# Causal mask of the row maxima carried by 26 more rows of the score products in two attention layers

## The chip, the cores and the metric

One core of a Trainium2 chip runs the whole program in one launch. The metric is device time in microseconds (us). TensorE (PE) multiplies, VectorE (DVE) reduces and copies, ScalarE (ACT) takes exponentials, GpSimd (POOL) masks probabilities, and SyncE (SP) issues nearly all transfers (DMAs). PE loads a weight tile (PEld) and streams the other operand past it; its clock stands at one of two levels, 1.2 or 2.4 GHz, and a granted clock of 1.00 in the rows below is the upper one.

## What is computed

A network of four layers on 8 x 512 tokens of width 256: two convolution layers, then two layers of attention, each followed by a mixture of experts. The change touches the two attentions, layers 2 and 3. Cut to what matters (layer 3 also turns q and k by a rotary embedding and weighs the result by gates):

```
qkv = hidden_states @ W_qkv                       # 16 query heads, 4 key heads, 16 wide
scores = jnp.einsum('bgrqd,bgkd->bgrqk', qg, k) * SCALE
causal = jnp.triu(jnp.ones((s, s), dtype=bool), k=1)
scores = jnp.where(causal, jnp.finfo(scores.dtype).min, scores)
attn = jax.nn.softmax(scores, axis=-1)
out = jnp.einsum('bgrqk,bgkd->bgrqd', attn, v)
```

## The kernel before

Each layer runs in stages with a barrier between them: projection (`project_plain` in layer 2, `project_rotary` in layer 3), `attention`, `project_out`, then the experts. In `attention` the work is cut into 32 units, one for a batch element and a key head with its 4 query heads (`U = B * NKV`). The unit's q and k lie as bf16 parts in 96 partitions of `q[j]` and `k[j]`, four buffers deep: a score in nearly full precision is one product with a contraction over 96 rows.

For each unit the kernel does five things. **Maxima**: `max_bank` (L1288) makes scores with queries on the partitions, in banks of `ps_m`, and VectorE reduces them to row maxima (`reduce`, L1431; L1439, L1441, L1442 and L1444 by shape). A head's 512 x 512 scores are 4 blocks of queries; block `qb` needs `(qb + 1) * 128` keys, and only its last 128 keys need the causal mask. That mask is added by a second product onto these 128 columns: the identity times `causal16`, which holds -1e30 above the diagonal (L1299). Five sweeps of two halves (two PSUM banks each) cover the 16 blocks. **Tops**: PE transposes the maxima (`turn_tops`, L1324), VectorE splits them into two bf16 rows (`split_tops`, L1453 and L1455), and SP copies these to partitions 96 and 97 of the unit's q (`put_tops`, L1232). Rows 96 and 97 of k are -1. **Exponentials**: `exp_unit` (L1315) makes the scores again with keys on the partitions over 98 rows, so with the maximum taken off, in ten pieces of 512 columns, alternating between two banks of `ps_t`; ScalarE takes the exponential of each (L1398). **Mask and values**: POOL zeroes what is not causal (L1262), and PE multiplies by the values (`weigh_values`, L1339). **Output**: ScalarE copies the sums (`copy_out`, L1405), PE transposes them (`turn_out`, L1352), VectorE divides (`normalise`, L1464 and L1470).

The order is written by hand, one list for each engine, with semaphores between them. In its step for unit u, PE first turns the tops of unit u + 1. Then for n = 0 to 9 it makes one half bank of maxima for unit u + 2 and the n-th exponential piece of unit u; after n = 5 it turns the output of unit u - 2, after n = 9 it multiplies the values of unit u - 1 (`unit`, L1355). Three waits matter below:

```
if half == 0 ...: pe.wait_ge(m_reduced, u * SW + n - 1)   # L1293, the sweep before last is reduced
if not (first and n < 2): pe.wait_ge(exped, u * UN + n - 1)  # L1310, the piece before last is through ScalarE
pe.wait_ge(m_reduced, u * SW + SW)                        # L1321, turn_tops: the last sweep is reduced
```

ScalarE takes the ten exponentials of unit u, then waits for the values' product of unit u - 1 and copies it out. SP in each step waits until the exponential pieces of unit u - 1 are made, loads q and k of unit u + 3 with six DMAs (`load`, L1215), then puts the tops of unit u + 1. The last two units of a stage (30 and 31) run with no maxima beside them, since all are done. At the stage's start VectorE sets constants (rows 96 and 97 of k, the values' tail, `ident16`, `causal16`), and the maxima of units 0 and 1 are made with no exponentials beside them. `out_weights` (L1504) lists what is loaded during the projection's stage: the output weights and the 128 x 128 mask.

Of the kernel before, what the change touches and what calls it, by code (L numbers as in the profile page):

```python
# [17 lines left out]
BF16 = mybir.dt.bfloat16  # L18
# [7 lines left out]
P = 128  # L26
# [9 lines left out]
GR = NH // NKV  # L36
E = 8
# [11 lines left out]
def host_constants():  # L49

    q, k = np.arange(P)[:, None], np.arange(P)[None, :]
    inv = np.float32(1.0) / np.float32(10000.0) ** (np.arange(0, HD, 2, dtype=np.float32) / np.float32(HD))
# [9 lines left out]
        "c_causal": np.where(k > q, np.float32(-1e30), np.float32(0)).astype(np.float32),  # L62
# [1089 lines left out]

def attention(net, layer, weights, scratch, values, gates):
# [9 lines left out]
    out = net.head_rows()  # L1163

# [10 lines left out]
    with ExitStack() as ctx:  # L1175
        sb = lambda name, shape, dt=F32: net.sb(f"{tag}_{name}", shape, dt, ctx)
        sem = lambda name: net.sem(f"{tag}_{name}")
        q = [sb(f"q{j}", [P, GR, S], BF16) for j in range(4)]
        k = [sb(f"k{j}", [P, S], BF16) for j in range(4)]
        v = [sb(f"v{j}", [P, TB, 32]) for j in range(4)]  # L1180
        probs = [sb(f"probs{j}", [P, UN, S]) for j in range(2)]
        ident16 = sb("ident16", [P, P], BF16)
        causal16 = sb("causal16", [P, P], BF16)
# [9 lines left out]
        const_ready = sem("const_ready")  # L1193
# [18 lines left out]
        with nc.Block() as block:  # L1212
            @block.sync
            def _(sp):
# [10 lines left out]

                def put_tops(u, j, first):
                    sp.wait_ge(top_ready, u + 1)
                    net.go_on(sp)
                    if not first:
                        sp.wait_ge(t_scored, (u - 3) * UN)  # L1230
                    for a in range(2):
                        sp.dma_start(q[j][6 * HD + a:6 * HD + a + 1, :, :], top_rows[j % 2][:, a, :]  # L1232
                                     ).then_inc(tops_in[j], 16)
# [12 lines left out]
                for u in range(1, 5):  # L1246
                    sp.wait_ge(t_scored, u * UN)
                    load(u + 3, (u + 3) % 4)
                    put_tops(u + 1, (u + 1) % 4, u < 3)
# [7 lines left out]
            def _(pool):  # L1257
                pool.wait_ge(v_const, 12)
# [25 lines left out]
            def _(pe):  # L1284
                pe.wait_ge(const_ready, 2)
                pe.wait_ge(v_const, 12)

                def max_bank(u, j, n, half, first):  # L1288

                    if n == 0 and half == 0:  # L1290
                        pe.wait_ge(loaded[j], (u - j) * 24 + 96)
# [12 lines left out]
                def exp_unit(u, j, n, first):  # L1304
# [8 lines left out]
                    for head, kb, at in pieces[kind]:  # L1313
                        width = (TB - kb) * P
                        last = pe.matmul(bank[:, at:at + width], k[j][0:98, kb * P:(kb + 1) * P],  # L1315
                                         q[j][0:98, head, kb * P:S], start=True, stop=True)
# [103 lines left out]
            def _(dve):  # L1420
                for j in range(4):
                    dve.memset(k[j][96:98, :], -1.0).then_inc(v_const, 1)
                    dve.memset(v[j][:, :, :], 0.0).then_inc(v_const, 1)
                dve.wait_ge(v_const, 8)
# [79 lines left out]
def out_weights(net, layer, ctx):  # L1504
# [4 lines left out]
    ahead.causal = ahead.tile("causal", [P, P], net.dram["c_causal"])  # L1509
# [1528 lines left out]
def layer_block(net, layer, total, source=None):  # L3038
# [5 lines left out]
    with ExitStack() as ctx:  # L3044
# [5 lines left out]
        with ExitStack() as early:  # L3050
            net.hold_elements(tag, early)
            to_out = out_weights(net, layer, early)
            with ExitStack() as attended:
                values = net.sb(f"L{layer}_values", [P, B * NKV, TB, HD], F32, attended)
# [64 lines left out]
```

## Time and profile before

| what | us |
|---|---|
| median of 3 runs | 2206.77 (2205.72 to 2208.07) |
| the profiled execution, its own time | 2206.85 |
| its span in the trace | 2205.1 |
| layer 2: first maxima product to the last exponential's start | 303.2 to 587.2 |
| layer 3: the same | 1298.8 to 1581.0 |

The two attentions are thus some 566 us of 2205. The profiled execution's own time and the median differ by less than 0.1 us; between the span and its own time lie 1.75 us outside the program.

### The profile page before, as it was taken

How to read it: one execution, taken by the hardware profiler on the slowest of the kernel's cores; microseconds unless marked ns; L12 is line 12 of the kernel's file. 1: busy time of each engine (PE TensorE's matmuls, PEld its weight loads, DVE VectorE, ACT ScalarE, POOL GpSimd, SP SyncE). 2: the span in 40 equal slices, each digit the busy share in tenths (PEclk: the TensorE clock that was granted, in tenths of full speed). 3: DMA queues.
4: the chain of work that ended last, by engine and by line, in shares of the span. 5: the costliest groups of instructions: out<-in, count | busy, mean ns of one | idle time of the engine just before them, and what ended most of it. 6: DMA issues, size and time to landing. Idle time of an engine off the chain costs nothing. (4 is left out here: it accounts for less than half of the span.)

```text
span 2205.1 us, 42880 instructions
## 1 busy us (share of the span) xinstructions
PE 1972.7 (89%) x15216; PEld 1603.7 (73%) x15216; DVE 1519.8 (69%) x2943; ACT 1259.2 (57%) x2206; POOL 662.8 (30%) x656
## 2 busy tenths in 40 slices
PE   8898769999888999899995749999884799999997
PEld 7787336566567889899994326666463799999997
DVE  3435668888477767566665768888469677777775
ACT  4344437777534443455653527777530688888884
POOL 2020002323200000488871003323200355555553
PEclk9999979999988999999997969999987899999999
DMA  2000342222033000465654342222033677777783
GB/s 99 1 1 0 85 115 58 63 55 63 17 115 91 20 20 20 78 115 120 100 79 128 86 98 61 62 56 62 16 115 101 200 211 233 217 217 232 209 227 85
DMA packets 171833, 216.67 MB, mean 98 GB/s; under 512 B 33209, under 2 KB 146402, under 8 KB 171554
## 3 DMA queue, kind: packets, MB, share of 16 engines
q1 hardware_dynamic: 141346, 173.22, 25.7%
q0 software_dynamic: 30336, 41.44, 11.5%
q8 instruction: 94, 1.54, 0.3%
q14 instruction: 57, 0.47, 0.1%
HBM read 159.28 MB, written 54.79 MB: 97 GB/s over the span
## 5 line engine op out<-in xcount | busy, mean ns | idle before, releaser
L1398 ACT ACTIVATE L_attn_probs<-L_attn_ps_t 128x512 f32<-128x512 f32 x640 | 359.7, 597 | 77.1 <-PE L_attn_ps_t L1315 68.5
L1297 PE MATMUL L_attn_ps_m<-L_attn_k,L_attn_q 96*128 96x512 bf16 (+3 forms) x1024 | 275.8, 310 | 29.5 <-DMA L_attn_k<-L_k_parts 27.5
L1262 POOL TENSOR_SCALAR_AFFINE_SELECT L_attn_probs<-L_attn_probs 128x512 f32<-128x512 f32 x256 | 153.3, 635 | 411.4 <-ACT L_attn_probs L1398 411.4
L1315 PE MATMUL L_attn_ps_t<-L_attn_q,L_attn_k 98*128 98x512 bf16 (+3 forms) x1024 | 246.5, 302 | 5.6 <-ACT L_attn_probs L1398 4.3
L2581 POOL DMA_INDIRECT out<-L_experts_result,L_moe_give x78 | 161.8, 2074 | 209.0 <-DVE L_experts_result L2753 197.1
L1299 PE MATMUL L_attn_ps_m<-L_attn_causal,L_attn_ident 128*128 128x128 bf16 x1024 | 198.3, 225 | 0.0
L2599 PE MATMUL L_experts_ps_y<-L_experts_w_high,L_experts_hT_low 128*128 128x256 f32 x624 | 179.6, 288 | 0.0
L2599 PE MATMUL L_experts_ps_h<-L_experts_xT_high,L_experts_w_low 128*128 128x256 f32 x624 | 177.7, 285 | 0.0
L2600 PE MATMUL L_experts_ps_h<-L_experts_xT_high,L_experts_w_high 128*128 128x256 f32 x624 | 177.5, 284 | 0.0
L2601 PE MATMUL L_experts_ps_h<-L_experts_xT_low,L_experts_w_high 128*128 128x256 f32 x624 | 177.4, 284 | 0.0
L2601 PE MATMUL L_experts_ps_y<-L_experts_w_low,L_experts_hT_high 128*128 128x256 f32 x624 | 176.4, 283 | 0.0
L2600 PE MATMUL L_experts_ps_y<-L_experts_w_high,L_experts_hT_high 128*128 128x256 f32 x624 | 176.3, 283 | 0.0
L1439 DVE TENSOR_REDUCE L_attn_top<-L_attn_ps_m 128x2 f32<-128x1024 f32 x128 | 156.3, 1221 | 18.5 <-PE L_attn_ps_m L1299 17.5
L2687 ACT ACTIVATE L_experts_full<-L_experts_ps_h,L_staged_b 128x256 f32<-128x256 f32 x312 | 130.3, 469 | 67.3 <-PE L_experts_ps_h L2601 67.3
L1297 PEld LDWEIGHTS L_attn_ps_m<-L_attn_k,L_attn_q 96*128 96x128 bf16 x1024 | 102.3, 100 | 87.3 <-issue 33.2
L2264 POOL DMA_INDIRECT L_roomy_token<-L_moe_rows,L_moe_take x80 | 81.5, 1018 | 273.1 <-DVEq L2238 245.5
L2738 DVE TENSOR_TENSOR L_experts_hT_low<-L_experts_full,L_experts_hT_high 128x512 fp32r<-128x512 f32 x156 | 107.6, 691 | 67.2 <-ACT L_experts_hT_high L2692 67.2
L1339 PE MATMUL L_attn_ps_v<-L_attn_probs,L_attn_v 128*32 128x512 f32 (+3 forms) x2048 | 151.1, 436 | 0.0
L2851 POOL DMA_INDIRECT L_moe_total<-L_experts_result,L_moe_give x80 | 128.2, 1602 | 39.4 <-DVE L_experts_result L3019 26.2
L2569 POOL DMA_INDIRECT L_experts_token<-L_moe_rows,L_moe_take x78 | 90.0, 1154 | 153.9 <-POOLq L1836 130.4
L1441 DVE TENSOR_REDUCE L_attn_top<-L_attn_ps_m 128x2 f32<-128x768 f32 x128 | 122.1, 954 | 2.4 <-PE L_attn_ps_m L1299 2.1
L1339 PEld LDWEIGHTS L_attn_ps_v<-L_attn_probs,L_attn_v 128*32 128x32 f32 x2048 | 60.0, 109 | 87.3 <-issue 76.3
(442 smaller groups left out, 5700.1 us busy)
## 6 DMA issues: line engine op xcount, KB each, us to landing
L_staged_w<-L_ffn_w SPq DMA_DIRECT2D x78, 1024.0 KB, 7.2
L_attn_q<-L_q_parts SPq DMA_DIRECT2D x64, 192.0 KB
L_attn_q<-L_q_parts SPq DMA_DIRECT2D x64, 128.0 KB
L_moe_rows<-L_wo_normed SPq DMA_DIRECT2D x16, 512.0 KB, 2.9
L_q_parts<-L_qkv_q_parts SPq DMA_DIRECT2D x32, 192.0 KB, 3.0
L_q_parts<-L_qkv_parts SPq DMA_DIRECT2D x32, 192.0 KB, 3.4
conv_x_channels<-x SPq DMA_DIRECT2D x8, 512.0 KB, 7.2
L_attn_q<-L_q_parts SPq DMA_DIRECT2D x64, 64.0 KB
```

Source lines behind the costliest of these rows:

```text
L1262: return pool.affine_select(out=block, in_=block, compare_op=ALU.is_ge, fill=0.0, base=0, pattern=columns, channel_multiplier=-1)
L1297: pe.matmul(bank[:, at:at + width], q[j][0:96, head, qb * P:(qb + 1) * P], k[j][0:96, 0:width], start=True, stop=False)
L1299: last = pe.matmul(bank[:, at + width - P:at + width], ident16[:, :], causal16[:, :], start=False, stop=True)
L1315: last = pe.matmul(bank[:, at:at + width], k[j][0:98, kb * P:(kb + 1) * P], q[j][0:98, head, kb * P:S], start=True, stop=True)
L1339: last = pe.matmul(ps_v[32 * r:32 * r + 32, kb * P:S], v[j][:, kb, :], src, start=kb == 0, stop=kb == TB - 1, tile_position=(0, 32 * r))
L1398: act.activation(probs[j % 2][:, place[unit], :], ps_t[:, n % 2, :], ACT.Exp, scale=scale).then_inc(exped, 1)
L1439: last = dve.tensor_reduce(t[:, head:head + 2, 3], banks, AX.X, ALU.max)
L2581: pool.indirect_dma_start(out=total, out_offset=bass.IndirectOffsetOnAxis(ap=tables.give[:, t:t + 1], axis=0), in_=result[t % GIVEN][:, :] ...
L2599: pe.matmul(out, left_low, right_high, start=first, stop=False)
L2600: pe.matmul(out, left_high, right_high, start=False, stop=False)
L2601: return pe.matmul(out, left_high, right_low, start=False, stop=last)
L2687: act.activation(full[:, j, :], ps_h[:, j, :], ACT.Relu, bias=staged.b1[:, ds(e, 1), j]).then_inc(relu_done, 1)
```

## The change

The 128 x 128 mask, its identity and the second product go. In their place q and k get 26 more rows, 98 to 123, filled once with constants whose product lies between -1 and 0 where a key is allowed (-1 on the diagonal itself) and at or below -2^25 where it is not (queries in groups of 5: one row for each group, levels 25 powers of two apart). A block's scores are now one product over 96 rows for the `qb * 128` columns left of the diagonal block (none for `qb` = 0) and one over 124 rows for the 128 columns of the diagonal block. Since that one also runs over rows 96 and 97, these must hold zeros in q while the maxima are made: `clear_tops` is one more DMA behind each later load, from a zero pair of rows. `q` and `k` are allocated before the projection (`attention_operands`), so that the constants' eight DMAs run with the output weights' load there. VectorE's constants shrink to the values' tail.

```diff
+LEVELS, LEVEL_STEP = 5, 25
+MASK_ROWS = -(-P // LEVELS)
+TOP_ROW = 6 * HD
+MASKED = TOP_ROW + 2 + MASK_ROWS
...
+def attention_operands(net, layer, ahead, ctx):
...
+    for j in range(4):
+        ahead.load(ahead.q[j][TOP_ROW:MASKED, :, :], net.dram["c_query_mask"].bitcast(BF16))
+        ahead.load(ahead.k[j][TOP_ROW:MASKED, :], net.dram["c_key_mask"].bitcast(BF16))
...
+                def clear_tops(j):
+                    sp.dma_start(q[j][TOP_ROW:TOP_ROW + 2, :, :], query_mask[0:2, :, :]).then_inc(loaded[j], 16)
...
                         load(u + 3, (j + 3) % 4)
+                        clear_tops((j + 3) % 4)
                     put_tops(u + 1, (j + 1) % 4, False)
...
-                pe.wait_ge(const_ready, 2)
-                pe.wait_ge(v_const, 12)
+                pe.wait_ge(v_const, 8)
+                weights.wait(pe)
...
-                        pe.wait_ge(loaded[j], (u - j) * 24 + 96)
+                        pe.wait_ge(loaded[j], (u - j) * 28 + 96)
...
-                        width = (qb + 1) * P
-                        pe.matmul(bank[:, at:at + width], q[j][0:96, head, qb * P:(qb + 1) * P], k[j][0:96, 0:width],
-                                  start=True, stop=False)
-                        last = pe.matmul(bank[:, at + width - P:at + width], ident16[:, :], causal16[:, :],
-                                         start=False, stop=True)
+                        width = qb * P
+                        if qb:
+                            pe.matmul(bank[:, at:at + width], q[j][0:TOP_ROW, head, qb * P:(qb + 1) * P],
+                                      k[j][0:TOP_ROW, 0:width], start=True, stop=True)
+                        last = pe.matmul(bank[:, at + width:at + width + P],
+                                         q[j][0:MASKED, head, qb * P:(qb + 1) * P],
+                                         k[j][0:MASKED, width:width + P], start=True, stop=True)
...
-                    dve.memset(k[j][96:98, :], -1.0).then_inc(v_const, 1)
...
-                dve.tensor_copy(ident16[:, :], net.ident[:, :]).then_inc(const_ready, 1)
-                weights.wait(dve)
-                dve.tensor_copy(causal16[:, :], weights.causal[:, :]).then_inc(const_ready, 1)
```

On PE, the start of a step in layer 2's attention, from the transposed tops to the second half of sweep 1. Before (`L_attn_ps_m` is the maxima's PSUM, `L_attn_ps_t` that of the exponential pieces; the last numbers are partitions x columns):

```order
L1324 MATMUL L_attn_ps_o<-ident,L_attn_top 16x128
L1297 MATMUL L_attn_ps_m<-L_attn_k,L_attn_q 128x512
L1299 MATMUL L_attn_ps_m<-L_attn_causal,L_attn_ident 128x128
L1315 MATMUL L_attn_ps_t<-L_attn_q,L_attn_k 128x512
L1297 MATMUL L_attn_ps_m<-L_attn_k,L_attn_q 128x512
L1299 MATMUL L_attn_ps_m<-L_attn_causal,L_attn_ident 128x128
L1315 MATMUL L_attn_ps_t<-L_attn_q,L_attn_k 128x384
L1315 MATMUL L_attn_ps_t<-L_attn_q,L_attn_k 128x128
L1297 MATMUL L_attn_ps_m<-L_attn_k,L_attn_q 128x384
L1299 MATMUL L_attn_ps_m<-L_attn_causal,L_attn_ident 128x128
L1297 MATMUL L_attn_ps_m<-L_attn_k,L_attn_q 128x128
L1299 MATMUL L_attn_ps_m<-L_attn_causal,L_attn_ident 128x128
```

And the same place after the change:

```order
L1351 MATMUL L_attn_ps_o<-ident,L_attn_top 16x128
L1323 MATMUL L_attn_ps_m<-L_attn_k,L_attn_q 128x384
L1325 MATMUL L_attn_ps_m<-L_attn_k,L_attn_q 128x128
L1342 MATMUL L_attn_ps_t<-L_attn_q,L_attn_k 128x512
L1323 MATMUL L_attn_ps_m<-L_attn_k,L_attn_q 128x384
L1325 MATMUL L_attn_ps_m<-L_attn_k,L_attn_q 128x128
L1342 MATMUL L_attn_ps_t<-L_attn_q,L_attn_k 128x384
L1342 MATMUL L_attn_ps_t<-L_attn_q,L_attn_k 128x128
L1323 MATMUL L_attn_ps_m<-L_attn_k,L_attn_q 128x256
L1325 MATMUL L_attn_ps_m<-L_attn_k,L_attn_q 128x128 x2
```

A half bank of one full block goes from 512 + 128 columns to 384 + 128, and one of a 384-key and a 128-key block from four products with 768 columns to three with 512. The places of the exponential pieces between them stay.

On SP, one step of layer 2's attention ahead of its loop (`L_q_parts` and `L_k_parts` are the projection's results in HBM). Before:

```order
L1218 DMA L_attn_q<-L_q_parts 48x2048
L1218 DMA L_attn_q<-L_q_parts 32x2048
L1218 DMA L_attn_q<-L_q_parts 16x2048
L1222 DMA L_attn_k<-L_k_parts 48x1x512
L1222 DMA L_attn_k<-L_k_parts 32x1x512
L1222 DMA L_attn_k<-L_k_parts 16x512
L1232 DMA L_attn_q<-L_attn_top_rows 1x16x128 x2
```

And after:

```order
L1238 DMA L_attn_q<-L_q_parts 48x2048
L1238 DMA L_attn_q<-L_q_parts 32x2048
L1238 DMA L_attn_q<-L_q_parts 16x2048
L1242 DMA L_attn_k<-L_k_parts 48x1x512
L1242 DMA L_attn_k<-L_k_parts 32x1x512
L1242 DMA L_attn_k<-L_k_parts 16x512
L1247 DMA L_attn_q<-c_query_mask 2x2048
L1255 DMA L_attn_q<-L_attn_top_rows 1x16x128 x2
```

One small DMA is put between a unit's load and the tops of another unit that SP issues next.

## Rows read from the trace of the kernel before

**Rows 1.** The page: its span, and the mask products (count, busy, mean ns)

```profile
span 2205.1 us, 42880 instructions
...
L1299 PE MATMUL L_attn_ps_m<-L_attn_causal,L_attn_ident 128*128 128x128 bf16 x1024 | 198.3, 225 | 0.0
```

**Rows 2.** Windows (length, busy us by engine, granted clock): unit 30, a steady unit

```profile
574.60:582.30 7.70, 6.35 (x54) 2.54 (x52) 0.96 (x3) 5.92 (x12) 2.59 (x6) 1.00 0.01 3
400.00:408.45 8.45, 8.45 (x88) 5.14 (x87) 7.09 (x12) 6.22 (x12) 2.58 (x5) 1.00 0.23 59
```

**Rows 3.** Timeline of ScalarE (start, duration, line), steady unit 13 and the next start

```profile
431.00 3.48 ACT L1398 ACTIVATE L_attn_probs<-L_attn_ps_t 128x512 f32<-128x512 f32 x6
434.82 2.24 ACT L1398 ACTIVATE L_attn_probs<-L_attn_ps_t 128x512 f32<-128x512 f32 x4 [0.34 <-PE L_attn_ps_t L1315]
...
439.45 3.48 ACT L1398 ACTIVATE L_attn_probs<-L_attn_ps_t 128x512 f32<-128x512 f32 x6
```

**Rows 4.** The same view of units 30 and 31, without maxima beside them

```profile
574.63 5.47 ACT L1398 ACTIVATE L_attn_probs<-L_attn_ps_t 128x512 f32<-128x512 f32 x10
...
582.32 5.47 ACT L1398 ACTIVATE L_attn_probs<-L_attn_ps_t 128x512 f32<-128x512 f32 x10
```

**Rows 5.** Timeline of PE in unit 13's step (ends are modelled, starts are not)

```profile
430.19 0.28 PE L1324 MATMUL L_attn_ps_o<-ident,L_attn_top 128*16 128x128 f32 x1
...
433.69 0.60 PE L1352 MATMUL L_attn_ps_o<-ident,L_attn_oT 128*128 128x128 f32 x4
434.12 0.38 PE L1297 MATMUL L_attn_ps_m<-L_attn_k,L_attn_q 96*128 96x512 bf16 x1
...
434.40 0.38 PE L1315 MATMUL L_attn_ps_t<-L_attn_q,L_attn_k 98*128 98x384 bf16 x2
...
436.04 0.38 PE L1315 MATMUL L_attn_ps_t<-L_attn_q,L_attn_k 98*128 98x256 bf16 x2
436.35 2.36 PE L1339 MATMUL L_attn_ps_v<-L_attn_probs,L_attn_v 128*32 128x512 f32 x32
```

**Rows 6.** Timeline of VectorE in the same step: first and last reduction

```profile
431.28 1.23 DVE L1439 TENSOR_REDUCE L_attn_top<-L_attn_ps_m 128x2 f32<-128x1024 f32 x1
...
437.57 0.41 DVE L1442 TENSOR_REDUCE L_attn_top<-L_attn_ps_m 128x2 f32<-128x256 f32 x1
```

**Rows 7.** Timeline of VectorE at layer 2's attention start, before the first exponential

```profile
301.17 0.22 DVE L1429 CAST L_attn_causal<-L_out_weights_causal 128x128 bf16<-128x128 f32 x1
...
307.21 1.23 DVE L1444 TENSOR_REDUCE L_attn_top<-L_attn_ps_m 128x4 f32<-128x1024 f32 x1 [0.21 <-PE L_attn_ps_m L1299]
...
317.86 0.96 DVE L1441 TENSOR_REDUCE L_attn_top<-L_attn_ps_m 128x2 f32<-128x768 f32 x1 [0.42 <-PE L_attn_ps_m L1299]
```

**Rows 8.** Timeline of PE there: its first product and what it waited for

```profile
303.16 0.59 PE L1297 MATMUL L_attn_ps_m<-L_attn_k,L_attn_q 96*128 96x512 bf16 x1 [12.94 <-DMA L_attn_k<-L_k_parts]
```

**Rows 9.** DMA issues of the tops (count, KB, us to landing)

```profile
L_attn_q<-L_attn_top_rows SPq DMA_DIRECT2D x128, 4.0 KB, 1.9
```

**Rows 10.** Timeline of SP: unit 13's issues; the projections' last early load, first store

```profile
242.95 0.46 SPq L157 DMA_DIRECT2D L_out_weights_causal<-c_causal  x1
251.94 0.77 SPq L665 DMA_DIRECT2D L_q_parts<-L_qkv_q_parts  x1
...
438.14 2.27 SPq L1222 DMA_DIRECT2D L_attn_k<-L_k_parts  x3
440.64 1.19 SPq L1232 DMA_DIRECT2D L_attn_q<-L_attn_top_rows  x2
...
1193.77 0.71 SPq L157 DMA_DIRECT2D L_out_weights_causal<-c_causal  x1
1219.49 2.38 SPq L881 DMA_DIRECT2D L_q_parts<-L_qkv_parts  x4
```

**Rows 11.** Timeline of ScalarE in unit 0 of layer 2, at half clock

```profile
320.59 0.60 ACT L1398 ACTIVATE L_attn_probs<-L_attn_ps_t 128x512 f32<-128x512 f32 x1 [21.97 <-PE L_attn_ps_t L1315]
...
324.54 0.60 ACT L1398 ACTIVATE L_attn_probs<-L_attn_ps_t 128x512 f32<-128x512 f32 x1 [0.26 <-PE L_attn_ps_t L1315]
```

More of the change, by code:

```diff
@@ L51, in host_constants @@
     q, k = np.arange(P)[:, None], np.arange(P)[None, :]
+    level, group = np.arange(P) % LEVELS, np.arange(P) // LEVELS
+    row = np.arange(MASK_ROWS)[:, None]
+    query_mask = np.where(row == group, np.float32(2.0) ** (-LEVEL_STEP * level.astype(np.float32)), 0)
+    key_mask = -np.where(row <= group, np.float32(2.0) ** (
+        LEVEL_STEP * np.where(row == group, level, LEVELS).astype(np.float32)), 0)
+    query_mask = np.concatenate([np.zeros((2, P)), query_mask]).astype(np.float32)
+    key_mask = np.concatenate([np.full((2, P), -1), key_mask]).astype(np.float32)
+    bf16_bits = lambda a: (np.ascontiguousarray(a).view(np.uint32) >> 16).astype(np.uint16)
     inv = np.float32(1.0) / np.float32(10000.0) ** (np.arange(0, HD, 2, dtype=np.float32) / np.float32(HD))
@@ L61, in host_constants @@
             np.float32) / np.float32(T + N),
-        "c_causal": np.where(k > q, np.float32(-1e30), np.float32(0)).astype(np.float32),
+        "c_query_mask": np.tile(bf16_bits(query_mask), (1, GR * TB)).reshape(2 + MASK_ROWS, GR, S),
+        "c_key_mask": np.tile(bf16_bits(key_mask), (1, TB)),
         "c_rope": np.ascontiguousarray(rope.astype(np.float32)),
@@ L1150, in _ @@
                 take_low(N_OF - 1)
+def attention_operands(net, layer, ahead, ctx):
+    ahead.q = [net.sb(f"L{layer}_attn_q{j}", [P, GR, S], BF16, ctx) for j in range(4)]
+    ahead.k = [net.sb(f"L{layer}_attn_k{j}", [P, S], BF16, ctx) for j in range(4)]
+    for j in range(4):
+        ahead.load(ahead.q[j][TOP_ROW:MASKED, :, :], net.dram["c_query_mask"].bitcast(BF16))
+        ahead.load(ahead.k[j][TOP_ROW:MASKED, :], net.dram["c_key_mask"].bitcast(BF16))
 def attention(net, layer, weights, scratch, values, gates):
@@ L1163, in attention @@
     out = net.head_rows()
+    q, k = weights.q, weights.k
+    query_mask = net.dram["c_query_mask"].bitcast(BF16)
     order = [("A", 0), ("B", 0), ("A", 1), ("B", 1), ("C", 0), ("A", 2), ("B", 2), ("A", 3), ("B", 3), ("C", 2)]
@@ L1177, in attention @@
         sem = lambda name: net.sem(f"{tag}_{name}")
-        q = [sb(f"q{j}", [P, GR, S], BF16) for j in range(4)]
-        k = [sb(f"k{j}", [P, S], BF16) for j in range(4)]
         v = [sb(f"v{j}", [P, TB, 32]) for j in range(4)]
         probs = [sb(f"probs{j}", [P, UN, S]) for j in range(2)]
-        ident16 = sb("ident16", [P, P], BF16)
-        causal16 = sb("causal16", [P, P], BF16)
         top = [sb(f"top{j}", [P, GR, TB]) for j in range(2)]
@@ L1231, in put_tops @@
                     for a in range(2):
[L1232 removed]
+                        sp.dma_start(q[j][TOP_ROW + a:TOP_ROW + a + 1, :, :], top_rows[j % 2][:, a, :]
                                      ).then_inc(tops_in[j], 16)
@@ L1248, in _ @@
                     load(u + 3, (u + 3) % 4)
+                    clear_tops((u + 3) % 4)
                     put_tops(u + 1, (u + 1) % 4, u < 3)
@@ L1257, in _ @@
             def _(pool):
-                pool.wait_ge(v_const, 12)
+                pool.wait_ge(v_const, 8)
                 def keep_causal(block, columns):
@@ L1314, in exp_unit @@
                         width = (TB - kb) * P
-                        last = pe.matmul(bank[:, at:at + width], k[j][0:98, kb * P:(kb + 1) * P],
-                                         q[j][0:98, head, kb * P:S], start=True, stop=True)
+                        last = pe.matmul(bank[:, at:at + width], k[j][0:TOP_ROW + 2, kb * P:(kb + 1) * P],
+                                         q[j][0:TOP_ROW + 2, head, kb * P:S], start=True, stop=True)
                     last.then_inc(t_scored, 1)
@@ L1508, in out_weights @@
     ahead.w_in = ahead.tile("w_in", [P, KC, C], source.rearrange("(k p) c -> p k c", p=P))
-    ahead.causal = ahead.tile("causal", [P, P], net.dram["c_causal"])
     return ahead
@@ L3053, in layer_block @@
             with ExitStack() as attended:
+                attention_operands(net, layer, to_out, attended)
                 values = net.sb(f"L{layer}_values", [P, B * NKV, TB, HD], F32, attended)
```

3 lines of the change are left out of this document (1 added, 2 removed).

## The prediction

> **What bounds the kernel now.** The change touches the two attentions only, so I read the page for the sizes first and then one steady step of an attention, engine by engine, to see which wait ends last there. The page puts 1024 mask products at 198 us busy [rows 1]; that is a modelled duration of overlapping instructions, not a price. The windows show a steady step as 8.45 us long with PE busy for all 8.45, VectorE for 7.09, ScalarE for 6.22, at full clock; unit 30, which has no maxima beside it, takes 7.70 with PE at 6.35 [rows 2]. Read alone, the first of these rows says that PE bounds the step and that whatever leaves PE leaves the time.
>
> The Trainium skill ("Perfetto Trace Analysis", section "Identifying the Most-Contended Engine") says that matmul busy time is a poor measure, because pipelined instructions look otherwise in the trace than they are. By the busy share the sum would be minus 54 us, by the chain below about half of that; unit 30's length agrees with the rule, since taking all maxima away frees far more PE work than the 0.77 us by which that unit is shorter.
>
> So I looked at what repeats. Unit 13's ten exponentials start at 431.00 and the next unit's at 439.45: the step is 8.45 us. Six run without a pause, then ScalarE waits 0.34 us for PE, then four more, the last ending at 437.06 [rows 3]. In unit 30 the ten take 5.47 us from first start to last end, against 6.06 in unit 13, and the next unit starts 7.69 us after [rows 4]. On PE in unit 13 the tenth piece goes out at 436.04, the values' product starts at 436.35, and the next step begins 8.45 us after 430.19, directly behind it [rows 5]. That makes a ring: exponentials one to eight, the tenth piece (which needs the eighth exponential's bank), the values' product, the next step's first piece, its exponential. PE's mask products lengthen this ring only where ScalarE waits for PE. VectorE runs a ring of its own: its last reduction ends at 437.98, which is 7.79 us after the step began [rows 5, 6], and PE needs it only for the next step's first product. It has about 0.65 us to spare.
>
> **The change part by part.**
>
> *PE's mask products, removed.* From 434.12 to 434.40 PE issues a product of 512 columns and one of 128, 640 in 0.28 us [rows 5], so 128 columns cost 0.056 us and the 16 masks of a unit 0.90 us. The new products have as many columns as the old ones without the mask, and 28 instead of 32 weight loads. The 124 contraction rows cost nothing: the mask product had 128 and stood in that price.
>
> How much of 0.90 us shortens the ring? Its upper bound is unit 30, with no maxima at all: 8.45 - 7.69 = 0.76 us [rows 3, 4]. Its lower bound counts only the masks that stand right before a piece for which ScalarE waits in any case: one ahead of the first piece, one between the transposes at 433.69 and the seventh piece at 434.40, 0.11 us together. Between them I take the exponentials by themselves. Ten take 6.06 us with maxima and masks and 5.47 without both; of these 0.59 us, what stays is the product half bank that PE must still issue between its transposes and the seventh piece, 0.28 - 0.056 = 0.22 us. Everywhere else the half bank without its masks (0.22 us) and a piece (0.22) fit inside the 0.54 us that two neighbouring exponentials are apart in unit 30 ((5.47 - 0.60) / 9), so the pieces are again released by ScalarE's banks. That gives 0.37 us, and the mask ahead of the first piece 0.06: **0.43 us a unit**. The step becomes 8.02 us. Units 0 to 29 of each stage have maxima beside them: 60 x 0.43 = 25.8 us.
>
> *What is late next.* VectorE's ring of 7.79 us then has only some 0.2 us to spare, and PE will wait for a reduction at two or three places of a step. I price these waits at nothing, because the pieces behind them wait for ScalarE until about the same moment.
>
> *The stage's start.* There no exponentials run, PE is at half clock and VectorE waits for it, 0.21 us before one reduction and 0.42 before another [rows 7], with a second 0.21 in unit 1 and the two first reductions also held by masks. At half clock a mask costs twice 0.056, so these gaps close: 0.84 us, up to 1.3. The second stage runs partly at full clock, so I take 1.0 each, 2.0 us in all, with 0 as the other end.
>
> *VectorE's constants, fewer.* They end at 301.39 now [rows 7], but PE's first product comes at 303.16, released by the load of k [rows 8]. This cover stays: nothing won. Were the load gone, up to 1.8 us could be won.
>
> *The zero rows, one more DMA in a step.* SP spends 0.60 us on each of the tops' issues [rows 10], the nearest row; I take 0.60, between 0.4 and 0.95. It stands behind unit u + 3's load and ahead of the tops of unit u + 1. Now these go out from 440.64 to 441.83 and land 1.9 us later [rows 9, 10], at 443.7, and PE needs them with the next step's first piece, some 0.4 us ahead of the exponential due at 447.90 (439.45 + 8.45). A step shorter by 0.43 and an issue of 0.60 leave 2.8 us of the 3.8. The load itself, issued to 440.41, is needed at 447.1 (430.19 + 2 x 8.45), and with the zero rows behind it still has over 3 us. So nothing; each 0.1 us beyond that slack would cost 6 us over both stages.
>
> *The constants' eight DMAs.* In the first projection the early loads end at 243.41 and the first store is issued at 251.94; in the second at 1194.48 and 1219.49 [rows 10]. Eight issues of 0.4 to 0.7 us fit in both gaps, and one load (64 KB) goes. They carry 573 KB. Cost nothing; if they did delay stores, 1 to 3 us in each.
>
> *Sum.* 25.8 + 2.0 = 27.8 us. Against the profiled execution's own 2206.85 us (its span is 2205.1 [rows 1], the median of the runs 2206.77) this gives 2179 us.
>
> **The rivals.**
>
> *PE alone is the bound.* Then all 0.90 us go, 60 x 0.90 = 54 us and the 2 of the starts: 2151. For it: PE's 8.45 of 8.45. Against it: unit 30 and VectorE's ring end at 7.7 to 7.8 us, so a step can't lose more than 0.65 to 0.76; at that floor 2159 to 2166. Chance 0.08 for anything below 2168.
>
> *VectorE or ScalarE takes over at once.* PE, early now, waits for reductions in the middle of a step, and the delay is passed on to the pieces; or only the two exposed masks count. Then 0.11 to 0.25 us a unit, 7 to 15 us: 2190 to 2200. For it: VectorE is left 0.2 us. Against it: reductions also start sooner when their banks have no masks. Chance 0.14.
>
> *The clock falls, and the kernel is slower.* PE now pauses some 0.4 us in each step, spread over several short waits. Where PE's clock is halved, the first four intervals between exponentials take 3.95 us [rows 11] instead of about 2.3 ((3.48 - 0.60) x 4 / 5 [rows 3]): 1.6 us lost in one such stretch. If every second unit held one, 30 x 1.6 = 48 us would be lost and 26 won, 2229; it decides from about 17 of the 60 units on. Against it: unit 30 leaves PE idle for 1.35 of 7.70 us and its granted clock is 1.00 [rows 2]. Chance 0.05.
>
> The Trainium skill ("TensorE: Matmul & The Clock Gate", section "A second HAM failure mode: psum-queue depth-cycling") says that short pauses between groups of matmuls, as PE goes round its PSUM banks, can make the clock swing between its levels. By that rule this rival would come true; the trace disagrees in the one unit that already has such pauses.
>
> *The change doesn't do what it says:* the zero rows or the tops come late, PE waits at a step's start, and the 26 us are eaten. It needs 2.8 us more delay than rows 9 and 10 show. About 2207. Chance 0.03.
>
> **How the numbers follow.** Forecast 2179, chance 0.70, with 2170 to 2188 as its own range (0.28 to 0.58 us a unit, 0 to 2.6 us at the starts). The range of 2168 to 2196 adds part of the second rival and leaves out the first, the third and the fourth. About 0.2%, 4.4 us, is what a measurement of this kernel can tell from no change. Faster by more: the forecast, the first rival and most of the second, 0.90; within it: part of the second and of the fourth, 0.04; slower: the third and the rest, 0.06.
>
> **What would show it.** In the changed kernel's trace a steady unit's first exponentials stand 8.0 us apart; ten take about 5.7 us; ScalarE's pause before the seventh is still there, near 0.3 us; PE is no longer busy for the whole step and waits for both ScalarE and the reductions; the granted clock stays 1.00; no product waits for a load or for tops. I am wrong if the step is below 7.8 us (PE's masks counted in full), if it stays above 8.25 (VectorE took over), or if the clock or the projections changed.

## The result, and the profile after

| | before | after |
|---|---|---|
| median of runs, us | 2207.42 (2205.72 to 2212.97, 4 runs) | 2182.39 (2179.18 to 2184.57, 4 runs) |
| profiled execution, us | 2206.85 | 2183.09 |
| its span, us | 2205.1 | 2181.4 |

The ratio is 0.9879, with a 95% interval of 0.9864 to 0.9895: the change makes the kernel about 25 us faster by the medians, 23.8 by the two profiled executions. Repeated runs of one kernel spread over 4 to 10 us, so below I compare small effects by the steps inside the attentions, which repeat to 0.01 us from one kernel to another where nothing in them differs.

Windows of the kernel after, as in [rows 2] (length, busy us of PE, PEld, DVE, ACT and POOL, then granted clock, DMA share, GB/s): a steady step of layer 2, a stretch of the same length in layer 3, unit 30 of layer 2.

```profile
400.00:408.04 8.04, 8.02 (x83) 4.72 (x81) 7.02 (x12) 6.02 (x12) 2.58 (x6) 1.00 0.24 62
1400.00:1408.04 8.04, 8.02 (x83) 4.54 (x81) 7.07 (x13) 5.89 (x12) 2.58 (x5) 1.00 0.23 61
560.99:568.68 7.69, 6.31 (x54) 2.54 (x52) 0.95 (x3) 5.91 (x13) 2.58 (x6) 1.00 0.01 1
```

PE is still shown busy for nearly the whole step at full clock, although a tenth of its work is gone. ScalarE's timeline (start, duration, line, idle before and releaser) in unit 0, unit 13 and the start of unit 14, answering to [rows 11, 3]:

```profile
319.15 0.60 ACT L1425 ACTIVATE L_attn_probs<-L_attn_ps_t 128x512 f32<-128x512 f32 x1 [20.71 <-PE L_attn_ps_t L1342]
...
424.39 3.25 ACT L1425 ACTIVATE L_attn_probs<-L_attn_ps_t 128x512 f32<-128x512 f32 x6
427.92 2.17 ACT L1425 ACTIVATE L_attn_probs<-L_attn_ps_t 128x512 f32<-128x512 f32 x4 [0.28 <-PE L_attn_ps_t L1342]
...
432.43 3.25 ACT L1425 ACTIVATE L_attn_probs<-L_attn_ps_t 128x512 f32<-128x512 f32 x6
```

The step is 432.43 - 424.39 = 8.04 us (8.45 before), the ten exponentials take 427.92 + 2.17 - 424.39 = 5.70 (6.06 before), and the pause before the seventh is 0.28 (0.34 before). PE's timeline of the following step answers to [rows 5]:

```profile
434.88 0.60 PE L1379 MATMUL L_attn_ps_o<-ident,L_attn_oT 128*128 128x128 f32 x4
435.32 0.33 PE L1323 MATMUL L_attn_ps_m<-L_attn_k,L_attn_q 96*128 96x384 bf16 x1
435.48 0.22 PE L1325 MATMUL L_attn_ps_m<-L_attn_k,L_attn_q 124*128 124x128 bf16 x1
435.54 0.38 PE L1342 MATMUL L_attn_ps_t<-L_attn_q,L_attn_k 98*128 98x384 bf16 x2
...
437.10 0.39 PE L1342 MATMUL L_attn_ps_t<-L_attn_q,L_attn_k 98*128 98x256 bf16 x2
437.42 2.36 PE L1366 MATMUL L_attn_ps_v<-L_attn_probs,L_attn_v 128*32 128x512 f32 x32
439.71 0.28 PE L1351 MATMUL L_attn_ps_o<-ident,L_attn_top 128*16 128x128 f32 x1
```

The diagonal product (124 rows, mask included) stands where the mask product stood, and the half bank between transposes and seventh piece takes 435.54 - 435.32 = 0.22 us instead of 0.28. Tenth piece, values' product and the next step's first product still follow one another without a gap.

Where the time went, in the two profiled executions:

| stretch, us | before | after | difference |
|---|---|---|---|
| layer 2: first maxima product to first exponential | 17.43 | 15.70 | -1.73 |
| from there to the first exponential of unit 30 | 254.05 | 241.84 | -12.21 |
| from there to the attention's last output | 20.60 | 20.61 | 0.0 |
| layer 3: first maxima product to first exponential | 16.02 | 15.70 | -0.32 |
| from there to the first exponential of unit 30 | 253.62 | 242.42 | -11.20 |
| from there to the attention's last output | 20.81 | 23.47 | +2.66 |
| the rest of the program | 1622.55 | 1621.65 | -0.90 |

The sum is -23.7, the difference of the spans. The last row says nothing about the change: over the profiled executions of all fourteen kernels of this document the rest of the program takes 1618.6 to 1625.8 us. Layer 2's first maxima product of the kernel after, answering to [rows 8]:

```profile
303.45 0.48 PE L1323 MATMUL L_attn_ps_m<-L_attn_k,L_attn_q 96*128 96x384 bf16 x1 [13.27 <-DMA L_attn_k<-L_k_parts]
```

### The profile page after: what moved, and what is told of

It reads as the page before. It is cut to its first block and busy times, and to the rows that moved or that the text cites. A ratio compares the mean times of both kernels' runs of the same rounds, so it can differ in the third digit from the quotient of the medians.

```text
span 2181.4 us, 42426 instructions
## 1 busy us (share of the span) xinstructions
PE 1947.4 (89%) x14960; PEld 1579.8 (72%) x14960; DVE 1507.6 (69%) x2931; ACT 1246.3 (57%) x2206; POOL 663.9 (30%) x656
## 5 line engine op out<-in xcount | busy, mean ns | idle before, releaser
L1425 ACT ACTIVATE L_attn_probs<-L_attn_ps_t 128x512 f32<-128x512 f32 x640 | 347.6, 595 | 64.7 <-PE L_attn_ps_t L1342 61.6
L1323 PE MATMUL L_attn_ps_m<-L_attn_k,L_attn_q 96*128 96x384 bf16 (+2 forms) x768 | 205.5, 287 | 30.8 <-DMA L_attn_k<-L_k_parts 27.1
L1325 PE MATMUL L_attn_ps_m<-L_attn_k,L_attn_q 124*128 124x128 bf16 x1024 | 176.7, 227 | 0.0
L2873 POOL DMA_INDIRECT L_moe_total<-L_experts_result,L_moe_give x80 | 130.0, 1625 | 38.5 <-issue 23.8
L1323 PEld LDWEIGHTS L_attn_ps_m<-L_attn_k,L_attn_q 96*128 96x128 bf16 x768 | 75.9, 101 | 81.6 <-issue 30.4
```

The lines of the kernel that those rows point to most:

```text
L1323: pe.matmul(bank[:, at:at + width], q[j][0:TOP_ROW, head, qb * P:(qb + 1) * P], k[j][0:TOP_ROW, 0:width], start=True, stop=True)
L1325: last = pe.matmul(bank[:, at + width:at + width + P], q[j][0:MASKED, head, qb * P:(qb + 1) * P], k[j][0:MASKED, width:width + P], start=T ...
L1425: act.activation(probs[j % 2][:, place[unit], :], ps_t[:, n % 2, :], ACT.Exp, scale=scale).then_inc(exped, 1)
```

## Layer 3 and the tail

Two of these rows need a look, layer 3's steps and its tail. Layer 3's steps are not all 8.04: inside the loop of four units they run 8.17, 8.10, 8.04, 8.04, mean 8.085 over the 24 steps from unit 5 to unit 29 (8.040 in layer 2; 8.456 in both before). PE's waits (us in total, times, longest), first of the kernel before over 400 to 540 us (layer 2), then of the kernel after over 400 to 540 and over 1400 to 1540 (layer 3, only the line that differs and its neighbour):

```profile
PEld L_attn_ps_m L1297 <- DVE L_attn_top L1439: 3.8, 16, 0.2
```

```profile
PEld L_attn_ps_m L1323 <- DVE L_attn_top L1462: 4.6, 18, 0.3
PEld L_attn_ps_m L1323 <- DVE L_attn_top L1467: 3.9, 17, 0.2
PEld L_attn_ps_t L1342 <- ACT L_attn_probs L1425: 3.4, 18, 0.2
PEld L_attn_ps_o L1351 <- issue: 3.4, 17, 0.2
```

```profile
PEld L_attn_ps_o L1351 <- DVE L_attn_top L1465: 2.6, 13, 0.2
PEld L_attn_ps_o L1351 <- issue: 0.8, 4, 0.2
```

Before, PE waited once per unit for a reduction, 3.8 / 16 = 0.24 us. In layer 2 it now waits twice for a reduction and once for ScalarE, (4.6 + 3.9 + 3.4) / 18 = 0.66 us a unit. So of the masks' 0.90 us some 0.42 became a shorter step, and another 0.42 became waits of PE. Layer 3 has the same three waits (4.4, 4.2 and 3.3 us in 17 units), and there the turning of the tops (L1351), a step's first product, waits for VectorE's last reduction too, 13 times in 17 units; in layer 2 it never does. VectorE's timeline, a step of layer 2 and one of layer 3:

```profile
431.99 0.28 DVE L1476 CAST L_attn_top_rows<-L_attn_ps_o 16x128 bf16<-16x128 f32 x1 [0.73 <-PE L_attn_ps_o L1351]
...
436.12 0.25 DVE L1487 RECIPROCAL L_attn_inv<-L_attn_ps_o 128x16 f32<-128x16 f32 x1
436.52 0.42 DVE L1493 TENSOR_TENSOR L_moe_x_channels<-L_attn_ps_o,L_attn_inv 128x256 f32 x1
...
438.85 0.42 DVE L1465 TENSOR_REDUCE L_attn_top<-L_attn_ps_m 128x2 f32<-128x256 f32 x1
...
1396.86 0.28 DVE L1476 CAST L_attn_top_rows<-L_attn_ps_o 16x128 bf16<-16x128 f32 x1 [0.43 <-PE L_attn_ps_o L1351]
...
1400.99 0.25 DVE L1487 RECIPROCAL L_attn_inv<-L_attn_ps_o 128x16 f32<-128x16 f32 x1
1401.38 0.17 DVE L1490 TENSOR_TENSOR L_attn_inv<-L_attn_inv,L_gates 128x16 f32<-128x16 f32 x1
1401.71 0.42 DVE L1493 TENSOR_TENSOR L_moe_x_channels<-L_attn_ps_o,L_attn_inv 128x256 f32 x1
...
1404.05 0.41 DVE L1465 TENSOR_REDUCE L_attn_top<-L_attn_ps_m 128x2 f32<-128x256 f32 x1
1405.01 0.28 DVE L1476 CAST L_attn_top_rows<-L_attn_ps_o 16x128 bf16<-16x128 f32 x1 [0.55 <-PE L_attn_ps_o L1351]
```

From the cast to the end of the last reduction VectorE takes 7.28 us in layer 2 and 7.60 in layer 3. The difference is the multiply by the gates (L1490), which only layer 3 has: from reciprocal to output it is 0.72 us there against 0.40. In layer 2 the last reduction is over at 439.27 and PE's next step starts at 439.71: 0.44 between them. In layer 3 0.32 of this is gone: in its steady units PE's step starts only 0.05 to 0.14 us after the reduction's end (0.41 to 0.45 in layer 2), and in some units of each loop of four it starts late.

The tail: windows of PE at layer 3's end (length, PE busy, granted clock, DMA share, GB/s), the two units without maxima of before, then unit 30, unit 31 and the last outputs of after; below them PE's products by the values in units 30 and 31 of after.

```profile
1568.42:1576.11 7.69, 6.31 (x54) 1.00 0.01 1
1576.11:1583.80 7.69, 5.68 (x49) 1.00 0.01 2
```

```profile
1542.69:1550.38 7.69, 6.31 (x54) 1.00 0.02 3
1550.38:1558.00 7.62, 6.32 (x29) 0.68 0.00 0
1558.00:1566.20 8.20, 5.76 (x64) 0.88 0.00 0
```

```profile
1547.46 2.36 PE L1366 MATMUL L_attn_ps_v<-L_attn_probs,L_attn_v 128*32 128x512 f32 x32
...
1555.70 4.46 PE L1366 MATMUL L_attn_ps_v<-L_attn_probs,L_attn_v 128*32 128x512 f32 x32
```

After unit 30 the clock fell to its lower level (1.2 GHz) for a part of the tail, and one unit's product by the values took 4.46 us instead of 2.36. From unit 30's start to the end of the attention it was 23.5 us instead of 20.8. That is the 2.7 us.

## The experiments

Steps below are means over those 24 steps, layer 2 / layer 3, from the starts of the first exponentials; medians come from 4 or more runs each (one for the kernel without gates); the kernel before had 2207.4 to 2208.2 us beside them.

| kernel | step L2 / L3, us | median, us |
|---|---|---|
| before | 8.456 / 8.456 | 2207.42 |
| after | 8.040 / 8.085 | 2182.39 |
| three products, exposed | 8.207 / 8.207 | 2188.48 |
| three products, hidden | 8.040 / 8.093 | 2181.97 |
| before, two casts more | 8.456 / 8.511 | 2210.02 |
| after, two casts more | 8.065 / 8.317 | 2187.47 |
| before without masks | 8.027 / 8.075 | 2180.87 |
| before with the transfers | 8.457 / 8.457 | 2206.50 |
| after without gates | 8.040 / 8.040 | 2180.57 |
| gates on GpSimd | 8.040 / 8.040 | 2181.67 |
| transposes at 3, 4, 5, 6 | 7.935 / 8.115 | 2175.97 |
| transposes at 2, 4, 6, 6 | 7.883 / 8.056 | 2171.47 |
| the same, gates on GpSimd | 7.889 / 7.883 | 2172.83 |
| transposes at 2, 4, 6, 8, gates on GpSimd | 7.969 / 7.972 | 2172.78 |

### Is it PE's work, or PE's place in the ring?

Three idle products per unit were put ahead of the seventh piece (`n == 6`), or early in the unit (`n == 2`):

```diff
+                    for _ in range(more):
+                        pe.matmul(bank[:, 0:P], q[j][0:TOP_ROW, 0, 0:P], k[j][0:TOP_ROW, 0:P], start=True, stop=True)
                     for head, qb, at in sweeps[n][half]:
...
-                            max_bank(u + 2, (j + 2) % 4, n // 2, n % 2, False)
+                            max_bank(u + 2, (j + 2) % 4, n // 2, n % 2, False, 3 if n == 6 else 0)
```

> The changed kernel with three idle 128-column products per unit on TensorE, put between the turning of the outputs and the seventh piece, the place where the exponentials wait longest (0.87 us from the sixth to the seventh instead of 0.58). What is computed stays the same. A 128-column product with its weight load takes 0.056 us, so 0.17 us of TensorE work per unit. Theory 'ring' (exponentials one to eight, tenth piece, values' product, first piece): the place is on the ring, so layer 2's steady step goes from 8.04 to 8.21 us, the interval before the seventh exponential from 0.87 to 1.04, layer 3's mean step from 8.09 to about 8.22, the whole 60 units by +8 to +10 us, time about 2191 us. Rival 'TensorE alone is the bound': +0.17 us per unit too, +10 us, 2192 us. The two agree here; the next kernel tells them apart.

> The changed kernel with the same three idle 128-column products per unit on TensorE (0.17 us), now ahead of the third group of the row maxima's products, early in the unit, where TensorE waits about 0.18 us for an exponential to free the next bank. What is computed stays the same. Theory 'ring': the work lies beside the exponentials, the step stays 8.04 us in layer 2 and about 8.09 in layer 3, time 2182 us within 3, at most +0.03 us per unit. Rival 'TensorE alone is the bound': the place doesn't matter, 8.21 us per step, +10 us, 2192 us.

ScalarE's timeline, unit 13 and the next start, exposed and then hidden:

```profile
429.12 3.25 ACT L1427 ACTIVATE L_attn_probs<-L_attn_ps_t 128x512 f32<-128x512 f32 x6
432.82 2.17 ACT L1427 ACTIVATE L_attn_probs<-L_attn_ps_t 128x512 f32<-128x512 f32 x4 [0.44 <-PE L_attn_ps_t L1344]
...
437.33 3.25 ACT L1427 ACTIVATE L_attn_probs<-L_attn_ps_t 128x512 f32<-128x512 f32 x6
```

```profile
426.55 3.25 ACT L1427 ACTIVATE L_attn_probs<-L_attn_ps_t 128x512 f32<-128x512 f32 x6
430.08 2.17 ACT L1427 ACTIVATE L_attn_probs<-L_attn_ps_t 128x512 f32<-128x512 f32 x4 [0.28 <-PE L_attn_ps_t L1344]
...
434.59 3.26 ACT L1427 ACTIVATE L_attn_probs<-L_attn_ps_t 128x512 f32<-128x512 f32 x6
```

The same 0.17 us of PE work costs 0.167 a step in one place (the pause grows from 0.28 to 0.44) and nothing in the other. "PE alone is the bound" falls. It also shows the price of a product: 0.167 / 3 = 0.056 us, the prediction's. In layer 3 the exposed work costs 0.122: with it all steps of both layers are 8.21, so the waits for VectorE that made layer 3 uneven cost nothing there any more. From first exponential to unit 30 the two attentions of the exposed kernel take 8.5 us more than those of the kernel after (8 to 10 expected); its median is only 6.1 us higher.

### Is VectorE next?

Before the reciprocal, in the kernel before and in the one after:

```diff
+                    for a in range(2):
+                        dve.tensor_copy(spare[:, a, :], net.ident[:, :])
                     dve.reciprocal(inv[:, :, :], heads[:, :, :, HD]).then_inc(inv_step, 1)
```

> The kernel before with two idle 128 x 128 casts per unit on VectorE, ahead of the reciprocal of each unit's sums (some 0.3 to 0.45 us by the smallest casts of the same engine in the trace). What is computed stays the same. Theory 'TensorE's ring sets the step, VectorE has 0.65 us to spare (0.3 in layer 3, where the gates' multiply lies in its ring too)': layer 2's step stays 8.455 us, layer 3's grows by 0 to 0.15 us, time 2207 to 2212 us. Rival 'VectorE is already in the ring of the kernel before': +0.3 to 0.45 us in every unit, +18 to +27 us.

> The changed kernel with the same two idle casts per unit on VectorE (0.3 to 0.45 us). What is computed stays the same. Theory 'after the change VectorE's ring is next: 0.25 us to spare in layer 2, none in layer 3': layer 2's step goes from 8.04 to 8.1 to 8.3 us, layer 3's from 8.09 to 8.4 to 8.55, in all +10 to +22 us, time 2192 to 2204 us. Rival 'VectorE has as much to spare as before': steps unchanged, 2182 us within 3.

The casts cost VectorE less than I had assumed, 0.26 us from the first cast to the reciprocal (VectorE's timeline of the kernel after with casts, layer 3):

```profile
1404.60 0.35 DVE L1489 CAST L_attn_spare<-ident 128x128 bf16<-128x128 f32 x2
1404.86 0.25 DVE L1490 RECIPROCAL L_attn_inv<-L_attn_ps_o 128x16 f32<-128x16 f32 x1
```

In the kernel before the 0.26 us vanish in layer 2 and cost 0.055 a step in layer 3. After, they cost 0.025 and 0.232. So VectorE has over 0.2 us to spare in layer 2 even after the change, and none in layer 3; before, it was some 0.2 from the bound there. The theory holds in kind; its steps of 8.1 to 8.3 for layer 2 (8.065) and 8.4 to 8.55 for layer 3 (8.317) and its 2192 to 2204 us (2187.47) were too high, since the casts are cheaper.

That it is the gates was tried by leaving their multiply out (layer 3's output then lacks the gates), and by moving it to GpSimd, onto the finished block:

```diff
-                    if layer == 3:
-                        dve.tensor_tensor(inv[:, :, :], inv[:, :, :], gates[:, ds(u, 1), :, :].rearrange(
-                            "p u t h -> p (u t) h"), ALU.mult).then_inc(inv_step, 1)
...
+                def gate(u, j):
+                    pool.wait_ge(o_done, u + 1)
+                    block = out[:, ds(u - j, TB), j, :].rearrange("p t (h d) -> p t h d", h=GR)
+                    pool.tensor_tensor(block, block, gates[:, ds(u, 1), :, :].rearrange(
+                        "p u t h -> p (u t) h").unsqueeze(3).to_broadcast([P, TB, GR, HD]), ALU.mult)
```

> The changed kernel without VectorE's multiply of layer 3's inverse sums by the gates (one small operation per unit; it leaves the gates out of layer 3's attention). Theory 'in layer 3 VectorE's ring, longer by this multiply, sets a part of the steps': layer 3's steps lose the pattern 8.04, 8.17, 8.10, 8.04 and are all 8.04 us as in layer 2, the 25 steady steps together shorter by 1.1 us. Rival 'the pattern comes from TensorE's own loop or from a transfer': it stays.

> The changed kernel with layer 3's multiply by the gates taken from VectorE and given to GpSimd, which applies it to the finished output block (128 x 256) three units later. What is computed stays the same. GpSimd is busy 50.8 of 160 us in the steady stretch, so it has room. Theory 'VectorE's ring sets a part of layer 3's steps': layer 3's steps all become 8.04 us as in the kernel without the multiply, the 25 steady steps together 1.1 us shorter, time 2179 to 2183 us. Rival 'GpSimd's work slows VectorE or comes late at the values' product': layer 3's step 8.1 us or more.

Both give 8.040 in layer 3, every step alike. PE's waits of the kernel with gates on GpSimd (1400 to 1540 us) have lost the wait for VectorE ahead of the tops' turning, and GpSimd takes the multiply at 626 ns (busy us, mean ns, no idle time before):

```profile
PEld L_attn_ps_o L1362 <- issue: 3.4, 17, 0.2
```

```profile
L1293 POOL TENSOR_TENSOR L_moe_x_channels<-L_moe_x_channels,L_gates x17 | 10.6, 626 | 0.0
```

So the uneven steps of layer 3 are VectorE's gates. They cost 24 x 0.045 = 1.1 us in all, too little to show in a median.

### Is it the masks alone?

The kernel before without its mask products (the row maxima then run over keys that should not count), and the kernel before with all transfers of the change:

```diff
-                        pe.matmul(bank[:, at:at + width], q[j][0:96, head, qb * P:(qb + 1) * P], k[j][0:96, 0:width],
-                                  start=True, stop=False)
-                        last = pe.matmul(bank[:, at + width - P:at + width], ident16[:, :], causal16[:, :],
-                                         start=False, stop=True)
+                        last = pe.matmul(bank[:, at:at + width], q[j][0:96, head, qb * P:(qb + 1) * P],
+                                         k[j][0:96, 0:width], start=True, stop=True)
```

> The kernel before without its 16 causal mask products per unit, and with nothing else of the change: the score products stay whole, as in the kernel before, no constants come with the output weights, no clearing transfers are issued. What it leaves out is the mask inside the row maxima, so they run over keys that should not count. Theory: the gain comes from these 16 x 0.056 = 0.90 us of TensorE work per unit and from nothing else, so layer 2's steady step is 8.04 us as in the changed kernel, layer 3's mean 8.09, 2180 to 2185 us (some -25 us against the kernel before). Rival: cutting each product in two, the longer contraction or the added transfers of the change cost something or help; then the step here differs from 8.04 by over 0.02 us in one or the other direction.

> The kernel before with all of its computing, mask products included, and with the transfers of the change added: the eight loads of the masks with the output weights in the projection's stage, the operands' buffers allocated there, one clearing transfer per unit in the loads' queue, and without VectorE's four memsets of -1. Theory: all of these are hidden or fill idle time; steady step 8.455 us in both layers, time 2207 us within 2.5. Rival: the clearing transfer, issued ahead of the put of the next unit's maxima, delays that put (0.6 us of issue each); since the put's rows are needed by the next unit's pieces, a delay past the 2.8 us of slack would show as waits of TensorE at the first piece and a longer step.

Without masks the step is 8.027 us in layer 2, so the new way of masking costs 0.013 us a step against no mask at all: cutting products in two and the longer contraction are nearly free. With the transfers the step is 8.457 and the ratio to before 0.9994 (0.9985 to 1.0004). SP's timeline of the kernel after shows why (the zero rows, then the tops):

```profile
433.48 0.27 SPq L1247 DMA_DIRECT2D L_attn_q<-c_query_mask  x1
433.97 1.19 SPq L1255 DMA_DIRECT2D L_attn_q<-L_attn_top_rows  x2
```

The zero rows take 0.27 us of issue, not the 0.60 I took, and the tops behind them delay no step.

### Can the ring be made shorter still?

The pause before the seventh exponential holds four transposes. They were spread over the unit (`TURN_AT` gives, by the piece's index, which transposes follow it):

```diff
-    TURN_AT, WEIGH_AT = 5, {9: (0, 1, 2, 3)}
+    TURN_AT, WEIGH_AT = {2: (0,), 3: (1,), 4: (2,), 5: (3,)}, {9: (0, 1, 2, 3)}
```

> The changed kernel with the four transposes that turn the outputs no longer in one group between the sixth and the seventh piece, but one behind each of the third to sixth pieces. What is computed stays the same. The two casts more on VectorE gave layer 3 a step of 8.32 us and layer 2 8.06, so VectorE's ring is near 8.09 us in layer 3 and near 7.8 in layer 2. Theory 'ring, then VectorE': three of four transposes (0.11 us each) leave the place where the exponentials wait, the interval before the seventh exponential falls from 0.87 to about 0.6, layer 2's step to about 7.8 (VectorE's ring), layer 3's stays at 8.05 to 8.1; -5 to -8 us, 2174 to 2178 us. Rival 'TensorE has no room behind the third to fifth pieces': each pause only moves, layer 2's step stays 8.0 to 8.04, 2182 us within 3.

> The changed kernel with the four transposes that turn the outputs put behind the second piece (one), the fourth (one) and the sixth (two) instead of all four behind the sixth. What is computed stays the same. Behind the second piece the three idle products (0.17 us) cost nothing, and a transpose is 0.11 us; with one behind each of the third to sixth pieces the step was 7.935 us in layer 2, 8.115 in layer 3. Theory 'ring': the exponentials' pauses behind the third and fifth pieces (0.49 to 0.56 us) go back, two of four transposes are hidden, layer 2's step is 7.82 us; layer 3 stays on VectorE's ring at 8.08 to 8.12. Time 2174 to 2177 us. Rival 'VectorE's ring is already next in layer 2': layer 2's step stays 7.93 with the loop's pattern of unequal steps.

> Both edits together: the transposes behind the second, fourth (two) and sixth piece, and layer 3's gates on GpSimd. What is computed stays the same. Theory 'TensorE's ring first, VectorE's ring close behind, longer in layer 3 by the gates': each edit alone gains little in layer 3, together layer 3's step falls to layer 2's of the kernel with the transposes alone (7.82 to 7.85 us), so 25 steps x 0.25 more than the transposes alone; time 2168 to 2172 us. Rival 'one of the two is enough': no better than the better of the two alone, 2175 us.

> As the kernel with both edits, but the transposes one each behind the second, fourth, sixth and eighth pieces. What is computed stays the same. The outputs are turned 1 us later, and VectorE normalises them between its reductions. Theory 'VectorE's ring is next': the normalising waits for TensorE, so VectorE's ring grows by the wait and the step is 7.8 to 8.1 us, not better than with two behind the sixth piece. Rival 'the pause before the seventh exponential is all that binds': another 0.11 us per unit, 7.71 us, down to the 7.69 of a unit without maxima.

(The third of these has the transposes as the second: one behind the second piece, one behind the fourth, two behind the sixth.) ScalarE's timeline of the second, layer 2, shows no pause before the seventh that the view marks, and steps of 7.91 and 7.87:

```profile
424.47 5.62 ACT L1427 ACTIVATE L_attn_probs<-L_attn_ps_t 128x512 f32<-128x512 f32 x10
...
432.38 5.57 ACT L1427 ACTIVATE L_attn_probs<-L_attn_ps_t 128x512 f32<-128x512 f32 x10
...
440.25 0.60 ACT L1427 ACTIVATE L_attn_probs<-L_attn_ps_t 128x512 f32<-128x512 f32 x1
```

Its PE waits in layer 3, and VectorE's waits of the fourth in layer 2:

```profile
PEld L_attn_ps_o L1351 <- DVE L_attn_top L1467: 4.0, 13, 0.3
```

```profile
DVE L_attn_inv L1499 <- PE L_attn_ps_o L1391: 0.9, 4, 0.2
```

What follows: one transpose each behind the third to sixth pieces gains 0.105 of the hoped-for 0.24 in layer 2 and loses 0.03 in layer 3. Its median, 2175.97, lies inside the expected 2174 to 2178 all the same, by luck: from first exponential to unit 30 the two attentions are together only 3.2 us shorter than in the kernel after, half of the 6.4 us between the medians. With one behind the second and fourth pieces layer 2's step is 7.883, 0.06 above what I expected (what holds it there stays open), and the kernel has the lowest median: 2171.47 us, ratio to before 0.9841 (0.9823 to 0.9859), below the change's own interval and below the expected 2174 to 2177. Layer 3 stays on VectorE, 8.056, until the gates leave it: together 7.883 (7.82 to 7.85 expected). These 24 x 0.17 = 4.2 us are plain in the steps; the medians of the two (2171.47, and 2172.83 where 2168 to 2172 was expected) don't show them. The rest of the program, which differs by up to 7 us between executions, can hide as much. With the last transpose behind the eighth piece VectorE waits for it in its normalising, 4 times in 18 units, and the step grows to 7.97 in both layers: the rival "only the pause binds" falls.

## Why the prediction was right, and where it was not

- **The ring.** Right. The step fell by 0.416 us in layer 2; 0.43 was predicted, between the ends 0.11 and 0.76. Ten exponentials take 5.70 (5.7 predicted), the pause is 0.28 (0.3), and the two kernels with idle products show that PE work counts only where ScalarE waits for it. Not quite half of the masks' 0.90 us shortened the step; most of the remainder stands as longer waits of PE, 0.66 us a unit instead of 0.24.
- **"I price these waits at nothing"** is the step that failed, in layer 3. All rows for it came from a unit of layer 2, whose last reduction ends 0.44 us ahead of PE's next step after the change; layer 3's VectorE has the gates too, which take 0.32 us of that, and layer 3's mean step is 8.085 instead of 8.040, 1.1 us in all. The rival "VectorE takes over" was right in its mechanism there, with a price of 0.045 a step instead of 0.2 to 0.3.
- **Units.** From first exponential to unit 30 the gain was 12.2 and 11.2, 23.4 us instead of 25.8: 0.7 from layer 2's smaller step and uneven first units, 1.7 in layer 3, of which the gates are 1.1.
- **The starts.** 1.73 and 0.32 us, 2.05 against 2.0; that the total fits is luck. The start takes 15.70 us in both layers of all eleven kernels without mask products, the kernel before without masks among them, so the gain is that of PE's masks, as predicted. But the start with masks varies, from 16.02 us (granted clock 0.71, layer 3 of the kernel before) to 17.43 (0.60, its layer 2, and layer 2 of the kernel before with the transfers): 0.3 to 1.7 us each, and not 1.0 each.
- **The transfers, the fewer constants.** Nothing that shows, as predicted: layer 2's first maxima product still waits for the load of k, and comes at 303.45 us (303.16 before). The zero rows' issue was 0.27 us and not 0.60.
- **The tail.** Not in the sum: 2.7 us lost at the lower clock in the profiled execution.
- **PE's busy share.** I expected PE no longer to be busy for the whole step. The windows still show 8.02 of 8.04; the waits appear at its weight loads (PEld) only, because the ends of matmuls are modelled.
- **The clock.** The rival fell where it mattered: a steady step has three or four waits of PE, 0.66 us in layer 2 where the rival took 0.4, and a granted clock of 1.00. The Trainium skill ("TensorE: Matmul & The Clock Gate", section "A second HAM failure mode: psum-queue depth-cycling") tells of a clock that swings where PE pauses between its groups of matmuls. The steady steps here, with such pauses, don't show it. In some tails the clock did fall, but no run shows whether by that way.

So 25.8 + 2.0 became 23.4 + 2.05, less 2.7 for the tail and 0.9 more from the rest: 23.7 us in the profiled executions, 25.0 by the medians. The median of 2182.39 lies 3.4 us above the forecast of 2179 and inside its own range. (The upper end of that range doesn't follow from its terms: 0.28 us a unit and nothing at the starts make 2190, not 2188.)

Open: whether the change makes such tails likelier. From unit 30's start to the attention's end the granted clock was below 1.00 (0.85 or 0.92) in 6 of 22 attentions of the eleven profiled executions with the shorter step, and in none of 6 of the three with the long one. These six tails took 21.8 to 23.5 us, all others 20.5 to 21.1. That could be chance, and no run was made to tell.

## What to carry to other kernels

Find the ring that repeats, and count of the removed work only what stands where the ring waits for it: of 0.90 us it was 0.42 here. Then work out how much the next ring has to spare in each stage that runs the same code, since one small operation (0.32 us) that only one layer has decided there. What still stood in the exposed place was worth more than moving the gates alone (1.1 us in the steps): spreading four transposes brought another 8 us by the ratios to before ((0.9879 - 0.9841) x 2207), and from first exponential to unit 30 the two attentions are 6.3 us shorter.

## What the runs showed of the hardware

Products of 128 columns, each with its own weight load, go out every 0.056 us at full clock and cost that in the step where ScalarE waits for PE (0.167 for three). In the stretch that followed layer 3's unit 30 the mean granted clock was 0.68, a part of it at the lower level (1.2 GHz), where the same stretch of the kernel before had 1.00; PE had run unit 30 alike in both, 6.31 us of 7.69. And GpSimd's multiply of 128 x 256 on a block in SBUF (626 ns) ran beside VectorE's reductions without lengthening any step.
